# The low part of the next block's tokens, computed on GpSimd instead of VectorE

## The diff under test

In every odd slot from slot 3 on, the subtraction `xl = X0 - xh` for the next block (blocks 2 to 23, 22 of them) leaves VectorE's order. GpSimd does it behind its second rotary sum and ahead of the product by the inverse sums. It counts in a semaphore of its own, on which TensorE waits for these blocks. Blocks 0 and 1 stay on VectorE.

```diff
         def project_queries(slot):
             ...
                 pe.wait_ge(ts["tokens_rounded"], u // 2 + 1)
-                pe.wait_ge(ts["tokens_left"], u // 2 + 1)
+                if u // 2 < 2:
+                    pe.wait_ge(ts["tokens_left"], u // 2 + 1)
+                else:
+                    pe.wait_ge(ts["later_tokens_left"], u // 2 - 1)
@@ vector
-            next_tokens_left(dve, next_block(slot))
@@ gpsimd
             if has(u):
                 rotary_sum(1, "keys_rotated")
             if parts and slot % 2 == 0:
                 weights_left(*parts[0])
+            b = next_block(slot)
+            if b is not None:
+                pool.wait_ge(ts["tokens_rounded"], b + 1)
+                nc.gpsimd.tensor_tensor(xl[:, b % 2], X0[:, cols(b)], xh[:, b % 2].bitcast(F32),
+                                        ALU.subtract).then_inc(ts["later_tokens_left"], 1)
             if has(u - 2):
                 pool.wait_ge(ts["inverse_sums"], u - 2 + 1)
```

More of the change, by code:

```diff
@@ L170, in local_semaphores @@
              "lower_weights_copied upper_weights_copied heads_ready heads_copied stream_zero stream_lower "
-             "stream_upper tokens_rounded tokens_left eps_set masks_ready weights_rounded weights_left "
+             "stream_upper tokens_rounded tokens_left later_tokens_left eps_set masks_ready weights_rounded weights_left "
              "tables_scaled attention_projected attention_added centred squared variances inverse_deviations "
```

## The program it belongs to

```
for i in range(6):
    x = attn_layer(shift_tokens(x), Wqkv[i], ...) + x       # qkv = x @ Wqkv; l2norm, rotary, window attention
    x = ffn_layer(shift_tokens(x), ln_g[i], ..., W2[i]) + x
```

## Where the time went without the edit

| | before |
|---|---|
| median of 3 runs | 463.47 us (462.68 to 464.72) |
| profiled execution | 464.32 us, span of its slowest core 462.6 us |
| cores of that execution | 455.7 to 462.6 us |
| PE busy | 426.4 us (92%) |
| DVE busy | 418.6 us (90%) |
| ACT busy | 393.4 us (85%) |
| POOL busy | 329.9 us (71%) |
| chain that ended last | PE 58%, ACT 16%, DVE 15%, issue 9% |

### One profiled run, no edit

How to read it: one execution, slowest core, us unless ns; L and a number is a source line. 1 busy time by engine, 2 the same in 40 slices (tenths; PEclk the granted TensorE clock), 3 DMA queues, 4 the chain that set the end, 5 groups by cost and what they waited for, 6 DMA issues and landing times.

```text
span 462.6 us, 15130 instructions; the slowest of 8 cores (455.7 to 462.6 us)
## 1 busy us (share of the span) xinstructions
PE 426.4 (92%) x5779; PEld 363.1 (78%) x5826; DVE 418.6 (90%) x744; ACT 393.4 (85%) x834; POOL 329.9 (71%) x312
## 2 busy tenths in 40 slices
PE   1887979999999999999999999899999999999984
PEld 1566768888888888888888888788888888888772
DVE  3877999999999999999999999999999999999774
ACT  3568869979999979989889899789989989889964
POOL 4865977876788767879778689658878868557310
PEclk9997999999999999999999999999999999999998
DMA  7852110420310221311041311040310100320000
GB/s 174 280 178 72 37 30 18 137 73 24 101 52 28 85 101 44 103 43 35 25 162 47 100 43 36 18 169 24 115 50 18 43 24 25 100 65 19 21 7 18
DMA packets 15295, 31.73 MB, mean 69 GB/s; under 512 B 2220, under 2 KB 6264, under 8 KB 14584
## 3 DMA queue, kind: packets, MB, share of 16 engines
q1 hardware_dynamic: 15224, 30.76, 22.3%
HBM read 18.39 MB, written 0.56 MB: 41 GB/s over the span
## 4 chain that ended last, share of the span: by engine, by line
PE 58%; ACT 16%; DVE 15%; issue 9%; DMA 1%; SPq 0%; ACTq 0%; DVEq 0%
PE ps L318 9%; PE ps L331 7%; PE ps L345 7%; PE ps L602 6%; PE ps L306 6%; PE ps L308 5%; PE ps L307 5%; PE ps L355 4%; DVE rprod L1172 3%; PE ps L501 3%; ACT qT L778 2%; DVE ssq L1115 2%; ACT L885 2%; DVE pr L1096 1%; PE ps L630 1%
## 5 line engine op out<-in xcount | busy, mean ns | idle before, releaser
L1172 DVE TENSOR_TENSOR rprod<-ps,tab 128x1024 f32<-128x1024 f32 x96 | 116.9, 1219 | 9.8 <-PE ps L308 5.5
L1306 POOL TENSOR_TENSOR qs<-rprod 128x512 f32<-128x512 f32 x96 | 122.3, 1289 | 0.0
L1342 POOL TENSOR_TENSOR pr<-pr,rinv 128x512 f32<-128x512 f32 x48 | 50.1, 1044 | 100.6 <-DVE rinv L1110 100.6
L1322 POOL TENSOR_TENSOR qs<-qs,rr 128x512 f32<-128x512 f32 x96 | 98.2, 1043 | 5.5 <-ACT rr L768 5.0
L306 PE MATMUL ps<-wh,xl 128*128 128x512 f32 x144 | 66.9, 465 | 6.8 <-DVE xl L1159 3.2
L331 PE MATMUL ps<-kT,qT 128*64 128x64 f32 x1536 | 56.1, 227 | 7.6 <-issue 3.7
L331 PEld LDWEIGHTS ps<-kT,qT 128*64 128x64 f32 x1536 | 49.5, 139 | 17.3 <-issue 13.9
L318 PE MATMUL ps<-con,qs 128*128 128x128 f32 x384 | 59.0, 277 | 0.3 <-DVE pt L1078 0.3
L1115 DVE TENSOR_REDUCE ssq<-sq 128x16 f32<-128x1024 f32 x48 | 58.3, 1214 | 0.7
L308 PE MATMUL ps<-wh,xh 128*128 128x512 f32 x144 | 58.2, 404 | 0.0
L307 PE MATMUL ps<-wl,xh 128*128 128x512 f32 x144 | 58.0, 403 | 0.0
(11 more groups left out here) (134 smaller groups left out, 950.9 us busy)
## 6 DMA issues: line engine op xcount, KB each, us to landing
vsh<-vnat SPq DMA_DIRECT2D x48, 192.0 KB, 2.4
raw<-in_Wqkv SPq DMA_DIRECT2D x5, 1536.0 KB, 8.0
wo<-in_Wo SPq DMA_DIRECT2D x6, 512.0 KB, 3.7
vsh<-vnat SPq DMA_DIRECT2D x36, 64.0 KB, 2.2
w<-in_W SPq DMA_DIRECT2D x6, 341.0 KB, 3.3
raw<-in_Wqkv SPq DMA_DIRECT2D x6, 256.0 KB, 8.3
w<-in_W SPq DMA_DIRECT2D x6, 192.0 KB, 2.7
rot<-in_rotary SPq DMA_DIRECT2D x1, 704.0 KB, 9.2
```

Source lines behind the costliest of these rows:

```text
L1172: return nc.vector.tensor_tensor(prod[:, :, j, :].rearrange("p c (h d) -> p c h d", d=DH), ps[:, bank, :].rearrange("p (h d) -> p h d", d= ...
L1306: nc.gpsimd.tensor_tensor(qs[:, u % 2, j].rearrange("p (h s d) -> p h s d", s=2, d=HALF), prod[:, 0, j].rearrange("p (h s d) -> p h s d", ...
L1322: nc.gpsimd.tensor_tensor(q3, q3, rr[:, 8 * j:8 * j + 8].unsqueeze(2).broadcast_to([P, 8, DH]), ALU.mult).then_inc(ts["normed"], 1)
```

## A guess before measuring

The prediction took TensorE, with VectorE nearly as full, to bound the kernel, and the gain to be limited by TensorE's waits for VectorE. It summed 463.5 - 1.3 - 1.4 = 460.8 us, range 458.0 to 463.6.

## Measured

The kernel now needs 0.65% less time.

The kernel takes 460.72 us (459.72 to 462.00) with the change and 463.16 us (462.15 to 466.95) without it. The ratio is 0.9935, with a 95% interval of 0.9913 to 0.9957: faster by about 0.65%.

The account below looks back on a forecast made before the run.

Parts of the forecast that it names:

- TensorE has 8.9 us of gaps left between 60 and 430 us, a cap on any gain: TensorE busy 361.1 of 370.0 us in that stretch; the remaining gaps of about 8.9 us cap what relieving another engine brings.
- The subtraction is 14 us of VectorE's work in 22 slots: VectorE, 22 odd slots: one subtraction took 0.77 us, counted as 0.65 us each for overlap, 14 us leaving VectorE.
- GpSimd needs 0.4 to 0.5 us and has 3 us free there: GpSimd before the product by the inverse sums: 128x128 subtraction estimated at 0.4 to 0.5 us, fitting 3.02 us of idle time.
- So the work added to GpSimd costs nothing on the path: GpSimd's subtraction would end by about 237.5 us, ahead of the projection starting at 238.47, so no cost on the path.
- the way to the other side: Late rotary sums on GpSimd delay `xl` and norm products: 0.1 us in each of 22 slots, 465.7 us; slower: chance 0.07.
- TensorE's two waits for the residual give 0.65 us each: Two TensorE waits for the attention residual, right behind the subtraction, total 3.5 us; each loses 0.65 us, together 1.3 us.
- The waits for the rotary product give most of 1.9 us, 1.4 us: Six waits of the chunk values for the rotary product total 1.9 us; mostly vanish as VectorE runs ahead, 1.4 us.
- Sum -2.7 us: Whole kernel: 1.3 us from the residual waits and 1.4 us from the rotary product waits, taking 463.5 to 460.8 us.

## Review

### Why the forecast held, and which steps of it did not

The kernel went from 463.16 to 460.72 us, ratio 0.9935 (0.9913 to 0.9957). The forecast was 460.8 us, with a range of 458.0 to 463.6. **The main cause of the gain is that VectorE no longer waits out GpSimd's operations in the odd slots.** The subtraction has two inputs in SBUF; where it stood it took 0.4 to 4.1 us, against 0.28 us when undisturbed, and always ended about 0.15 us behind the end of a GpSimd operation. With the change made, a spare subtraction of the same kind at the old place, which nothing needs, gave a kernel of 465.67 us, while a spare sum of the same 0.28 us with a single input gave 460.84 us. The forecast had the direction and the number right, but it took the gain for work that leaves VectorE; that the total came so near it is partly luck, as the terms show.

The Trainium skill, page "SBUF — State Buffer", section "Who interferes with whom", says that a VectorE instruction with two SBUF inputs contends with a GpSimd instruction that reads SBUF, one with at most one does not outside the two-port modes, and that `tensor_reduce` never contends on trn2. The two spare operations agree: 0.43 to 2.69 us for the one, 0.274 to 0.277 us for the other.

Point by point:

- *TensorE has 8.9 us of gaps left between 60 and 430 us, a cap on any gain.* Right in direction, wrong in size. The 8.9 us are those of the slowest core, where the product that adds the masks ran nearly always without a record: it is recorded once on that core and 48 times on another, whose gaps in the same stretch were 370.0 - 367.36 = 2.64 us. Of the 8.9 us, 21 gaps of 0.16 us and 21 of 0.07 us stood where that record is missing, 4.8 us in all. The real cap was about 4.1 us on the slowest core, and after the change 1.9 us are left.
- *The subtraction is 14 us of VectorE's work in 22 slots.* **This is the step that failed.** VectorE's busy time on the page did fall by 14.9 us, but the work is 22 x 0.28 = 6.2 us. The rest is waiting, and a wait of one operation is not a fixed cost: it depends on when the subtraction starts within a GpSimd operation, and on whether it gets in behind that one (0.4 to 1.0 us in nearly all cases) or waits out those behind it as well (2.3 us in slot 21 or 31, 4.1 us in slot 5, where a weight residue stands between the rotary sums). The spread was in the traces before the change; a median of 0.77 us hid it.
- *GpSimd needs 0.4 to 0.5 us and has 3 us free there.* Right: 0.45 to 0.50 us, and its waits for VectorE's reciprocals fell from 85.7 to 76.5 us.
- *So the work added to GpSimd costs nothing on the path.* Wrong once. In slot 5 GpSimd has weight residues on both sides of its first rotary sum, and `xl` came 1.4 us after TensorE wanted it. The row on TensorE, then GpSimd's row of operations:

```profile
62.35 0.47 PE L306 MATMUL ps<-wh,xl 128*128 128x512 f32 x1 [1.39 <-POOL xl L1344]
```

```profile
58.06 1.31 POOL L1308 TENSOR_TENSOR qs<-rprod 128x512 f32<-128x512 f32 x1
59.29 1.32 POOL L1317 TENSOR_TENSOR wl<-raw,wh 128x512 fp32r<-128x512 f32 x1
60.53 1.31 POOL L1308 TENSOR_TENSOR qs<-rprod 128x512 f32<-128x512 f32 x1
61.75 0.50 POOL L1344 TENSOR_TENSOR xl<-X,xh 128x128 fp32r<-128x128 f32 x1
```

  Slot 6 grew by 1.1 us. This is the mechanism that the forecast gave as the way to the other side, as 0.1 us in each of 22 slots; it came as 1.1 us in a single one. With `xl` taken one step earlier in that slot the wait was 0.16 us.
- *TensorE's two waits for the residual give 0.65 us each.* Wrong in size. The two waits, 3.5 us, went away whole, because they were the stretched part of two subtractions of 4.11 and 2.27 us. They were also a matter of that core: of the other seven, four had one such wait, of 1.1 us, and three had none.
- *The waits for the rotary product give most of 1.9 us, 1.4 us.* Of the 1.9 us, 0.6 us are left, as forecast, but those are waits of the weight loads, which overlap TensorE's products. The products themselves had waited 0.7 us, and about 0.15 us after the change, so this term was worth some 0.6 us. This is the row of before:

```profile
PE ps L389 <- DVE rprod L1172: 0.7, 2, 0.4
```

- *Sum -2.7 us.* The measured -2.4 us is made of other parts: on the median core of the profiled execution +1.1 us in slot 6 and -2.0 us behind it. The metric takes the slowest core, and there the gain is larger. Averaged over the runs on one chip, the slowest core of an execution took 462.4 us before and 459.1 with the change and a spare sum, 3.3 us less, but the median core 458.9 and 457.3, only 1.6 us less. Before, each core could lose 1.2 us in slots 22 and 32 by whether VectorE got in between two GpSimd operations. The slowest core of the profiled execution was one that lost there, and it lost 2.9 us in slot 6 besides (12.28 us against a median of 9.39).

### What to carry to other kernels

When an operation's duration spreads widely at one size, it may be waiting inside its own bar, as this one was. Take the shortest duration as its work, look at what GpSimd runs during the long ones, and ask of each VectorE operation with two SBUF inputs whether it meets a row of GpSimd operations. Here such an operation was better placed on GpSimd itself, in its order. Left on VectorE and moved behind the residual, where GpSimd was idle in only about half of the slots, it made the kernel 0.85% slower than before: on most cores it took 0.29 us in 11 of 22 slots, but about 1.4 us in four others. Then look for the slot in which GpSimd is fullest, as the average idle time there says nothing about it. With a metric of the slowest of many cores, a stall that hits one core at random counts for more than its average: here the slowest core gained 3.3 us where the median core gained 1.6.

### What the runs showed that was not expected

- A VectorE operation that waits for GpSimd can wait out two or more consecutive GpSimd operations: 2.27 us with one running and one behind it, 2.67 us with one and two behind it (1.28, 1.29 and 0.47 us), 4.11 us with one running and three behind it, all of 1.29 us. In slot 31 on other cores it got in after the first and took 1.03 us. What decides between the two, no run here shows.
- The bound of the squared norms on VectorE, `gs<-ssq` with 16 elements, stretches too, with a single SBUF input and a constant: 0.16 us at the shortest, 1.69 us at the longest, in slot 5, where it ends 0.03 us behind GpSimd's `xl`. So the subtraction on GpSimd can hold VectorE up here in its turn.

```profile
L1125 DVE TENSOR_SCALAR gs<-ssq x48: 159/175/1686, 18.6 to 427.8; 128x16 f32<-128x16 f32 x48
```

  The Trainium skill, page "SBUF — State Buffer", section "Who interferes with whom", counts `tensor_scalar` among the operations that can enter a two-port mode and then contend. The row agrees in that it stretches; which mode it ran in, no run here shows.
- GpSimd's own times hardly moved while VectorE waited. In the kernel before, the median of a rotary sum was 1.28 us both where the subtraction waited it out and where it was nowhere near, and 1.33 us where the subtraction had got in just as the sum began.
